# Exponents of two banks at once in the last units, and a last product whose weights carry the scale and whose bias is added on TensorE

**Profiler page.** How to read it: one execution, slowest core, us unless ns; L and a number is a source line. 1 busy time by engine, 2 the same in 40 slices (tenths; PEclk the granted TensorE clock), 3 DMA queues, 4 the chain that set the end, 5 groups by cost and what they waited for, 6 DMA issues and landing times.

```text
span 875.8 us, 12425 instructions
## 1 busy us (share of the span) xinstructions
PE 797.7 (91%) x4639; PEld 344.7 (39%) x4639; DVE 748.8 (85%) x996; ACT 625.4 (71%) x1196; POOL 230.3 (26%) x176
## 2 busy tenths in 40 slices
PE   8999998999999999999999999999999987998032
PEld 5443343333343434333433433333334322874021
DVE  7898997899999999999999999999999721988877
ACT  4539975778778787877787878778778897522065
POOL 7985064406640717000000000000000000202345
PEclk9999997999999999999999999999999999999555
DMA  9438170509050514132232314050500000000002
GB/s 241 161 149 141 26 206 37 73 3 205 5 73 5 70 21 55 28 48 38 37 45 31 55 20 64 11 73 2 74 1 2 2 2 1 1 1 0 0 1 96
DMA packets 15959, 46.04 MB, mean 53 GB/s; under 512 B 4203, under 2 KB 11131, under 8 KB 11579
## 3 DMA queue, kind: packets, MB, share of 16 engines
q1 hardware_dynamic: 15563, 44.74, 26.4%
q10 hardware_dynamic: 336, 0.51, 0.2%
HBM read 34.23 MB, written 10.49 MB: 51 GB/s over the span
## 4 chain that ended last, share of the span: by engine, by line
PE 81%; DVE 10%; ACT 5%; POOL 2%; issue 1%; DMA 0%; SPq 0%; DVEq 0%; POOLq 0%; ACTq 0%
PE ps L478 29%; PE ps L467 27%; PE ps L446 15%; ACT t L764 3%; PE ps L436 3%; DVE t L1405 2%; DVE t L1127 1%; PE ps L579 1%; DVE t L1266 1%; PE ps L582 1%; DVE t L1199 1%; POOL t L865 1%; PE ps L487 1%; ACT t L770 1%; PE ps L581 1%
## 5 line engine op out<-in xcount | busy, mean ns | idle before, releaser
L1127 DVE TENSOR_REDUCE t<-ps 128x1 f32<-128x1024 f32 x512 | 604.9, 1219 | 53.9 <-PE ps L446 45.5
L764 ACT ACTIVATE t<-ps 128x512 f32<-128x512 f32 x1024 | 531.9, 602 | 129.8 <-PE ps L467 127.0
L467 PE MATMUL ps<-t,t 50*128 50x512 f32 x1024 | 352.0, 446 | 2.3 <-ACT t L764 0.6
L446 PE MATMUL ps<-t,t 48*128 48x512 f32 x1024 | 301.8, 455 | 1.8 <-DVE t L1127 1.4
L478 PE MATMUL ps<-t,t 128*32 128x512 f32 x2048 | 275.3, 610 | 7.9 <-ACT t L764 7.9
L467 PEld LDWEIGHTS ps<-t,t 50*128 50x128 f32 x1024 | 160.7, 186 | 292.4 <-ACT t L764 274.9
L865 POOL TENSOR_TENSOR t<-t,t 128x256 f32<-128x256 f32 (+9 forms) x64 | 101.4, 1597 | 546.8 <-DVE t L1150 536.4
L446 PEld LDWEIGHTS ps<-t,t 48*128 48x128 f32 x1024 | 122.0, 185 | 50.5 <-DVE t L1127 25.8
L865 POOL TENSOR_TENSOR t<-t 128x512 f32<-128x512 f32 (+4 forms) x44 | 76.8, 1745 | 61.4 <-DVE t L1266 51.8
L478 PEld LDWEIGHTS ps<-t,t 128*32 128x32 f32 x2048 | 40.4, 108 | 80.5 <-ACT t L764 50.5
L681 PE MATMUL ps<-t,t 128*128 128x128 bf16 x32 | 4.1, 310 | 38.3 <-ACT t L842 38.3
(11 more groups left out here) (196 smaller groups left out, 417.0 us busy)
## 6 DMA issues: line engine op xcount, KB each, us to landing
t<-k_parts SPq DMA_DIRECT2D x84, 128.0 KB, 5.3
t<-q_parts SPq DMA_DIRECT2D x84, 128.0 KB, 6.5
q_parts<-t SPq DMA_DIRECT2D x4, 1024.0 KB, 6.4
k_parts<-t SPq DMA_DIRECT2D x4, 1024.0 KB, 9.3
t<-xT SPq DMA_DIRECT2D x2, 1024.0 KB, 14.8
t<-x SPq DMA_DIRECT2D x4, 512.0 KB, 12.2
layer_out<-t SPq DMA_DIRECT2D x7, 256.0 KB, 2.2
t<-tab_fwd SPq DMA_DIRECT2D x1, 1728.0 KB, 14.3
```

Of the source, the lines that this page charges most:

```text
L446: last = pe.matmul(mx_ps[slot][:, n, :], q_ring[b][r, tile * P:(tile + 1) * P], k_ring[b][r, k0:k0 + CHUNK], start=True, stop=True)
L467: pe.matmul(ex_bank(e), k_ring[b][r, j * P:(j + 1) * P], q_ring[b][r, c * CHUNK:(c + 1) * CHUNK], start=True, stop=True).then_inc(S("score ...
L764: act.activation(probs[4 * (n % 2) + r][:, :], ex_bank(4 * n + r), ACT.Exp).then_inc(S("probs_ready"), 1)
L1127: dve.tensor_reduce(mx[:, g // UNITS % 2, g % UNITS, half:half + 1], mx_ps[slot], AX.XY, ALU.max).then_inc(S("mx_free"), 1)
```

**Timings so far.**

- time, median of 3 runs: 889.09 us (878.44 to 898.51)
- profiled execution: 877.36 us, span 875.8 us
- busy: TensorE, VectorE, ScalarE, GpSimd: 797.7, 748.8, 625.4, 230.3 us
- 700 to 720 us (last units), busy of 20 us: TensorE, VectorE, ScalarE, GpSimd: 16.38, 5.74, 18.83, 0.73 us, granted clock 1.00
- 840 to 850 us (stage 3), busy of 10 us: the same: 3.49, 8.32, 6.46, 3.61 us, granted clock 0.50
- 850 to 860 us (stage 3), busy of 10 us: the same: 3.96, 8.69, 6.92, 7.20 us, granted clock 0.50

**Reference program.**

```python
# stage 1: attention, 16 heads of 16 columns, softmax over 2048 keys
q, k, v = x * rotation, x * entangle, x
x = layernorm(x + softmax(q @ k.T / 4) @ v)
# stage 2: autocorrelation with the context through FFTs, top-k delays
x = layernorm(x + xattn(x, ctx))
# stage 3: quantised product
x_scale = max(amax(abs(x), -1), 1e-6) / 127
x_q = clip(round(x / x_scale), -128, 127)
out = (x_q @ weight_q.T) * x_scale * weight_scale + bias
x = layernorm(x + out)
```

**Modification.** In the last 19 units ScalarE takes the exponents of two neighbouring banks with one instruction, and TensorE issues the scores in pairs. In stage 3 the weights are multiplied by `weight_scale` beforehand (during the last head) and split into two float32r parts; the quantised rows stay float32 and are transposed as such; the reciprocals `xinv` are turned into rows on TensorE and multiply the bias row there, into the same PSUM sum, so that VectorE's scaling by `xscale` gives product and bias at once, and adds x in the same instruction. `fill` multiplies a table by itself into a bank that nobody reads. GpSimd's `with_bias` and `add_x2` and the addition of VectorE at the end are gone.

```diff
@@ TensorE, units
+            if n >= WIDE_UNIT:
+                before, middle, behind = 0, 2, 2
+            elif n == WIDE_UNIT - 1:
+                behind += 1
...
-                at = next_scores(at, 1)
+                if not late:
+                    at = next_scores(at, 1)
@@ TensorE, stage 3
+        def fill(n, bank):
+            for _ in range(n):
+                pe.matmul(ps[:, bank, 0:2 * P], tab_fwd[:, 1, 0, :], tab_fwd[:, 1, 0:2, :], start=True, stop=True)
...
         for k in range(GROUPS):
-            pe.wait_ge(S("xqb_ready"), k + 1)
+            mine, other, out_at = 2 * (k % 2), 2 * ((k + 1) % 2), 4 + 2 * (k % 2)
+            if k == 0:
+                pe.wait_ge(S("nbias2_ready"), 1)
+                fill(6, other + 1)
+            else:
+                fill(4, other + 1)
+            pe.wait_ge(S("xinv_ready"), k + 1)
+            for n in range(4):
+                last = pe.transpose(ps[0:1, other, n * P:(n + 1) * P], xinv[:, 4 * k + n:4 * k + n + 1], ident[:, :])
+            last.then_inc(S("xinvT_ps"), 1)
+            fill(2, other + 1)
+            pe.wait_ge(S("xq_ready"), 4 * k + 4)
             for n in range(4):
                 for c in range(CT):
-                    last = pe.transpose(ps[:, k % 2, o:o + 64].bitcast(BF16), xqb[:, 4 * k + n, c * P:(c + 1) * P],
-                                        identb[:, :])
+                    last = pe.transpose(ps[:, mine + n // 2, n % 2 * D + c * P:n % 2 * D + (c + 1) * P],
+                                        xq[:, n, c * P:(c + 1) * P], ident[:, :])
...
+            pe.matmul(out[0], xinvT[:, k % 2, 0, :], fb_row[:, :], start=True, stop=False)
+            pe.wait_ge(S("xqT_sb"), k + 1)
             for n in range(4):
-                for c in range(CT):
-                    last = pe.matmul(..., xqT[:, 4 * k + n, c * P:(c + 1) * P], wffn[:, c, :], ...)
+                if n:
+                    pe.matmul(out[n], xinvT[:, k % 2, n, :], fb_row[:, :], start=True, stop=False)
+                for i, (c, w) in enumerate(((0, w_high), (0, w_low), (1, w_high), (1, w_low))):
+                    last = pe.matmul(out[n], xqT[:, 4 * k + n, c * P:(c + 1) * P], w[:, c, :], start=False, stop=(i == 3))
@@ ScalarE, units
+            act.activation(probs_all[:, 4 * (n % 2) + r:4 * (n % 2) + r + 2, :], ps[:, b:b + 2, :], ACT.Exp)\
+               .then_inc(S("probs_ready"), 2)
@@ ScalarE, stage 3
+            act.wait_ge(S("xinvT_ps"), k + 1)
+            act.activation(xinvT[:, k % 2, :, :]..., ps[0:1, 2 * ((k + 1) % 2), :], ACT.Copy).then_inc(S("xinvT_sb"), 1)
             if k + 1 < GROUPS:
-                norm2(k + 1, 0, 2)
-            act.wait_ge(S("xq_ready"), 4 * k + 4)
-            act.activation(xqb[:, g, :], xq[:, :, :], ACT.Copy, bias=-ROUND).then_inc(S("xqb_ready"), 1)
-            if k + 1 < GROUPS - 1:
-                norm2(k + 1, 2, 4)
+                norm2(k + 1, 0, 2 if k + 1 == GROUPS - 1 else 4)
@@ GpSimd
+            if h == H - 1:
+                link(pool.tensor_copy(w_scaled[:, :, :], wffn_int8[:, :, :]))
+                tt(w_scaled..., ws_b..., ALU.mult).then_inc(S("w_scaled"), 1)
+                pool.wait_ge(S("w_high"), 1)
+                tt(w_low[:, :, :], w_scaled[:, :, :], w_high[:, :, :].bitcast(F32), ALU.subtract).then_inc(S("w_low"), 1)
...
-        for k in range(GROUPS):
-            with_bias(k)
-            if k >= 2:
-                add_x2(k - 2)
@@ VectorE
-                                         xscale[:, t:t + 1], ws_b[:, :], ALU.mult, ALU.mult)\
+                                         xscale[:, t:t + 1], x2[:, t, :], ALU.mult, ALU.add)\
...
+        moments3(1)
         scale_out(2)
-        moments3(1)
...
-        dve.tensor_tensor(y3[:, 12:16, :], y3[:, 12:16, :], x2b[:, 12:16, :], ALU.add).then_inc(S("y3_ready"), 1)
```

More of the change, by code:

```diff
@@ L151, in decoder_layer @@
     q_ring = [sb(o, [P, L], F32R) for o in (O_KQ + 8 * KB, O_Y, O_RING + 8 * KB)]
-    probs = [sb(O_P + 2 * KB * n, [P, CHUNK]) for n in range(8)]
+    probs_all = sb(O_P, [P, 8, CHUNK])
+    probs = [probs_all[:, n, :] for n in range(8)]
     o_sb = [sb(O_OSB + 2 * KB * n, [P, CHUNK]) for n in range(2)]
@@ L160, in decoder_layer @@
     attn = [sb(O_V + KB * b, [P, NT, DH]) for b in range(RING)]
-    bo_b, ws_b, fb_b = mid([P, D]), mid([P, D]), mid([P, D])
-    wffn_int8, wffn = mid([P, CT, D], I8), mid([P, CT, D], BF16)
+    bo_b, ws_b = mid([P, D]), mid([P, D])
+    wffn_int8 = mid([P, CT, D], I8)
+    fb_row = mid([1, D])
     w16, e16 = mid([18, 16]), mid([16, 18])
@@ L175, in decoder_layer @@
     small = Region(O_S, O_RING)
-    ident, identb = small([P, P]), small([P, P], BF16)
+    ident = small([P, P])
     cols = small([P, 5 * CT])
@@ L203, in decoder_layer @@
     x2 = sb(O_Y, [P, NT, D])
-    x2b = sb(O_KV, [P, NT, D])
     TILE_OF = [0, 8] + [t for n in range(1, 8) for t in (n, 16 - n)]
@@ L209, in decoder_layer @@
     per127 = sb(O_KV + 20 * KB, [P, 4])
-    xqb = sb(O_KV + 24 * KB, [P, NT, D], BF16)
-    xqT = sb(O_KV + 32 * KB, [P, NT, D], BF16)
+    xinvT = sb(O_KV + 48 * KB, [1, 2, 4, P])
+    xqT = sb(O_KV + 24 * KB, [P, NT, D], F32R)
+    w_scaled = sb(O_RING, [P, CT, D])
+    w_high, w_low = (sb(O_RING + 2 * KB * n, [P, CT, D], F32R) for n in (1, 2))
     y3 = sb(O_SP, [P, NT, D])
@@ L221, in decoder_layer @@
     LAST_MAX = LEFT - AHEAD - 1
-    WIDE_FROM = 4 * (LAST_MAX + 3)
+    WIDE_UNIT = LAST_MAX + 3
+    WIDE_FROM = 4 * WIDE_UNIT
     WIDE_RING = (1, 2, 3, 4, 5, 6)
@@ L339, in _ @@
         load(sp, 2, 2)
-        late = [(block_ones, "tab_block"), (bo_b, "bo_b"), (ws_b, "ws_b"), (fb_b, "fb_b"), (sign, "tab_sign"), (w16, "tab_w16"), (e16, "tab_e16")]
+        late = [(block_ones, "tab_block"), (bo_b, "bo_b"), (ws_b, "ws_b"), (sign, "tab_sign"), (w16, "tab_w16"), (e16, "tab_e16")]
         for t, name in late:
             sp.dma_start(t[:, :], A[name]).then_inc(S("late_in"), 16)
+        sp.dma_start(fb_row[:, :], A["fb_b"][0:1, :]).then_inc(S("late_in"), 16)
         sp.dma_start(wffn_int8[:, :, :], A["wffnT_bytes"].bitcast(I8).rearrange("(c p) n -> p c n", p=P))\
           .then_inc(S("late_in"), 16)
-        assert len(late) + 1 == LATE_LOADS
+        assert len(late) + 2 == LATE_LOADS
         for h in range(H):
@@ L672, in _ @@
             last.then_inc(S("z_ps"), 1)
-        pe.wait_ge(S("wffn_ready"), 1)
+        def fill(n, bank):
+            for _ in range(n):
+                pe.matmul(ps[:, bank, 0:2 * P], tab_fwd[:, 1, 0, :], tab_fwd[:, 1, 0:2, :], start=True, stop=True)
+        pe.wait_ge(S("w_low"), 1)
+        pe.wait_ge(S("late_in"), 16 * LATE_LOADS)
         pe.wait_ge(S("z_sb"), NF)
         for k in range(GROUPS):
-            pe.wait_ge(S("xqb_ready"), k + 1)
+            mine, other, out_at = 2 * (k % 2), 2 * ((k + 1) % 2), 4 + 2 * (k % 2)
[10 more added lines that the diff above has]
+            pe.wait_ge(S("xq_ready"), 4 * k + 4)
@@ L678, in _ @@
             for n in range(4):
                 for c in range(CT):
-                    o = 128 * n + 64 * c
-                    last = pe.transpose(ps[:, k % 2, o:o + 64].bitcast(BF16), xqb[:, 4 * k + n, c * P:(c + 1) * P],
-                                        identb[:, :])
+                    last = pe.transpose(ps[:, mine + n // 2, n % 2 * D + c * P:n % 2 * D + (c + 1) * P],
+                                        xq[:, n, c * P:(c + 1) * P], ident[:, :])
             last.then_inc(S("xqT_ps"), 1)
-            pe.wait_ge(S("xqT_sb"), k + 1)
@@ L685, in _ @@
             if k >= 2:
                 pe.wait_ge(S("y3_made"), 4 * (k - 1))
+            pe.wait_ge(S("xinvT_sb"), k + 1)
+            out = [ps[:, out_at + n // 2, n % 2 * D:(n % 2 + 1) * D] for n in range(4)]
+            pe.matmul(out[0], xinvT[:, k % 2, 0, :], fb_row[:, :], start=True, stop=False)
+            pe.wait_ge(S("xqT_sb"), k + 1)
             for n in range(4):
-                for c in range(CT):
-                    last = pe.matmul(ps[:, 4 + 2 * (k % 2) + n // 2, n % 2 * D:(n % 2 + 1) * D],
-                                     xqT[:, 4 * k + n, c * P:(c + 1) * P], wffn[:, c, :],
-                                     start=(c == 0), stop=(c == CT - 1))
+                if n:
+                    pe.matmul(out[n], xinvT[:, k % 2, n, :], fb_row[:, :], start=True, stop=False)
+                for i, (c, w) in enumerate(((0, w_high), (0, w_low), (1, w_high), (1, w_low))):
+                    last = pe.matmul(out[n], xqT[:, 4 * k + n, c * P:(c + 1) * P], w[:, c, :], start=False, stop=(i == 3))
@@ L746, in _ @@
         act.wait_ge(S("consts_in"), 16)
-        act.activation(identb[:, :], ident[:, :], ACT.Copy).then_inc(S("consts_in"), 16)
+        act.sem_inc(S("consts_in"), 16)
         for t in range(NCT):
@@ L766, in _, with pair @@
         HIGH_PIECES = L // (2 * P)
+        def pair(n, r):
+            if r == 0:
+                act.wait_ge(S("quads_done"), n + 1)
+            act.wait_ge(S("scores_ready"), 4 * n + r + 2)
+            b = ex_at(4 * n + r)
```

(48 more changed lines are left out.)

**Outcome.** The kernel now needs 1.5% more time.

The changed kernel took 890.72 us (median of four runs, 888.22 to 892.32), the kernel before 883.77 us beside it (median of 898.51, 889.09, 878.44 and 878.10 us). The ratio is 1.0154, interval [1.0132, 1.0177]: slower by about 1.5%. The profiled execution took 888.22 us with a span of 886.7 us, 10.9 us longer than that of before.

What follows compares the result with a forecast made beforehand. ScalarE was to bound the last 19 units, and a TensorE-ScalarE loop the tail in place of VectorE. Counted from 889.09 us, 3 us less in the units and 1 us more in the tail gave 886 us, range 872 to 897.

Steps and rivals of the forecast that it cites:

- The last units: In the last 19 units, where ScalarE sets the pace, a paired exponent takes 0.95 to 1.02 us, saving about 3 us.
- VectorE's gain: In the tail, VectorE gains 5 to 7 us without GpSimd's long additions, and 1.2 us from its own last addition.
- TensorE's loop: In the tail, the path moves from VectorE to TensorE and ScalarE, about 9.5 us per group from product to product.
- The tail: After the units, four groups end near 868 to 872 us; about 1 us longer despite VectorE's gain.
- The way to slower that it named: In the tail, filling doesn't hold the clock; the loop at half rate costs some 20 us: about 908 us, chance 0.10.

**Why the prediction was wrong.**

The prediction was 886 us, about 3 us less than before and within its noise; the kernel came out 1.5% slower (ratio 1.0154, interval [1.0132, 1.0177]). That its 890.72 us lie near 886 us, inside the stated 872 to 897, is luck: the forecast was counted down from 889.09 us, a median of scattered executions (878.44 to 898.51), while the profiled executions went from 877.36 us up to 888.22 us. Its own sum, 3 us less and 1 us more, would have given 887 us.

**Main cause.** The bias was moved to TensorE as products of one row. In the first three groups the granted clock falls from 1.00 to 0.50 in the middle of these products and the weight products between them, and the filling behind them (products into a bank that nobody reads) runs at 0.50 too; in the fourth it falls in the last step. With as many float32 products of 128 rows in their place, which also multiply other data, and all else the same, the clock stays at 1.00 and the last stage, from its first normalisation to the end, takes 49.4 us; with one row it takes 63.4 us. These 14.0 us are nearly the whole of the 15.6 us by which that stage grew from its 47.8 us; the last units, some 5 us faster, hide a part of it in the total. The kernel before ran that stage at a clock of 0.50 throughout, but TensorE was busy there for 11.67 of 48 us, VectorE for 35.94.

The runs give an account of the stage that adds up:

| last stage | us | step |
|---|---|---|
| before | 47.8 | |
| new stage without bias and turning | 41.3 | -6.5, with the additions of GpSimd and VectorE gone |
| and with the reciprocals turned and copied | 45.3 | +4.0, of which some 1.5 in a group at half clock |
| and with four products of 128 rows per group | 49.4 | +4.1, with that group at full clock again |
| one row each, as changed | 63.4 | +14.0 |

Of the 14.0 us, a third is the time of one-row products at full clock. There a bias and a weight step of a tile are spaced at 0.62 + 0.66 us, against 0.43 + 0.47 us with 128 rows. With the first weight step of 0.74 us a group's products would take 4.58 us on the chain, against 3.46 us: 1.1 us per group, or 4.5 us. The half clock costs some 10 us: the products of the four groups took 6.47, 6.31, 5.64 and 5.04 us, in all 5.1 us over 4.58 us each, and the filling and turning behind the first three took 5.0 us more than with 128 rows. Against that, the first weight products started 0.6 us sooner behind the first normalisation.

**The last units: right, but too small.** Expected were 0.95 to 1.02 us for a pair of exponents and about 3 us saved. The pair is spaced at 0.92 us, a unit takes 1.83 us where it took 2.13 us (four units from 712.71 to 721.21 us), which for 19 units is an estimated 5.7 us, and with the paired exponents alone the kernel took 872.25 us, ratio 0.993 [0.9887, 0.9973]. The first normalisation of the last stage came 6.7 us earlier there (821.34 against 828.01 us), and 4.7 us in the changed kernel.

**VectorE's gain: right, but hidden.** Expected were 5 to 7 us from GpSimd's additions and 1.2 us from VectorE's own last addition. Two normalisations of VectorE fell from 1,421 to 407 ns each. Where VectorE sets the pace, in the kernel that leaves out the bias and the turning, the stage takes 6.5 us less than before. In the Trainium skill, "SBUF — State Buffer", section "SBUF: two separate sides", VectorE and GpSimd share a port pair as an exclusive lock: a VectorE operation with two SBUF inputs, or a GpSimd operation that reads SBUF, holds it for its whole instruction if it starts first, and the other is blocked. The trace of before agrees: VectorE's operation of 0.16 us took 2.35 us beside an addition, from 853.15 to 855.50 us, when the addition ended too. In the changed kernel this gain is hidden: VectorE waits 15.7 us for normalised rows and 9.0 us for products.

**TensorE's loop: the step that failed.** The prediction saw that the path moves from VectorE to a loop of TensorE and ScalarE, but sized it at 9.5 us per group; it is 13.5 us (12.8 us the third time). It took the products' rate from rows at full clock with 50 or 128 rows, 0.43 us for a bias product and 0.1 to 0.19 us for a weight product, and let its sum hold that clock. This fits the kernel with 128-row products, where a tile takes 0.90 us and the products of one group start 8.5 to 9.2 us behind those of the group before. A tile of one-row products took 1.28 us at full clock and 2.30 us at half. Counted from the first normalisation, the last product ended after 53.2 us (876.54 less 823.35), where the prediction's 868 to 872 us, on the time line of the kernel before, mean 40 to 44 us. The tail that was to grow by 1 us grew by 15.6 us.

In the Trainium skill, "TensorE: Matmul & The Clock Gate", section "Why this matters for your kernels", a single product of 32 rows takes the same time as one of 128. No run here has 32 rows; a product of one row was spaced at 0.62 us, against 0.43 us with 128 rows, at a clock of 1.00.

**The way to slower that it named: half right.** It said that the filling may not hold the clock, at some 20 us. The clock did fall, but for half of the loop, and filling was not the remedy: without it the stage was shorter by 4.9 us (58.5 us). Nor do gaps alone account for it: with 128-row products TensorE waited 1.4 us for ScalarE ahead of the weight products of the first two groups, no less than the 1.2 us of the changed kernel, and the clock held. Gaps can matter, though: with the reciprocals turned but no bias products, the clock fell once, behind two windows in which TensorE was busy 1.02 and 1.08 of 2.00 us.

ScalarE's order was a side matter in the one traced execution: with the next group's normalisation ahead of the copy of the reciprocals, the stage was 1.5 us shorter. The two-part weights, twice as many products, cost the end little while the clock held: without the bias VectorE waited 1.1 us for products in the whole stage.

Left open: why the clock falls in one-row products. The 128-row products also multiply other data, and no run had the bias row in another type or number of rows. The steps also follow each other less closely: at full clock the profile has 12 records of products of the changed kernel in a window of 2 us (859 to 861 us) and 16 of the kernel with 128 rows (840.76 to 842.76 us), both with TensorE busy 2.00 us. Whether the rows, the data or this lower rate lets the clock fall, no run separates.

**What to carry to other kernels.**

When small work is moved to TensorE to relieve another engine, price it at the rate of its own shape, and check the granted clock around it: here a tile's one-row product took as long as its four weight products (0.62 and 0.66 us at full clock), and the clock fell for both and for the filling behind them. Ask also what the moved work ties together; turning a small column through TensorE and back bound the next group's normalisation to the end of this group's products, 4.0 us in all, some 1.5 of them from a fall of the clock. Filling products that stand in the chain must give back more than their own time; here 11.5 us of them gave back some 6.6 us.

**What the runs showed of the hardware.**

- The granted clock fell to 0.50 while TensorE was busy 2.00 of 2.00 us by the profile (835 to 837 us of the changed kernel), and was 1.00 at the same busy share at 859 to 861 us; before the fall TensorE had waited 1.18 us. The busy share of a window alone doesn't tell its clock.
- A float32 product of 256 columns with one row was spaced at 0.62 us, with 128 rows at 0.43 us, both at a clock of 1.00; the weight products behind it at 0.66 and 0.47 us per four.
- One exponent over two PSUM banks (1,024 elements) is spaced at 0.92 us, two over one bank each at 1.06 us.
